# Seven PSUM banks in one pool, each with a list of its uses, and a new order of the calls on all engines

### What is the reference?

```python
def layer0(query, context, Wq, Wk, Wv, Wo, g_q, g_c, g_out):      # H = 16 heads of 32
    q_norm, c_norm = rmsnorm(query, g_q), rmsnorm(context, g_c)
    Q, K, V = q_norm @ Wq, c_norm @ Wk, c_norm @ Wv                # split into heads
    attn = softmax(einsum("bhqd,bhkd->bhqk", Q, K) * 32 ** -0.5)   # with the mask
    out = einsum("bhqk,bhkd->bhqd", attn, V) @ Wo
    return rmsnorm(query + out, g_out)

def layer1(Q, K, V, W_q, W_k, W_v, W_o, w1, b1, w2, b2):          # H = 8 heads of 16
    attn = softmax(einsum("bqhd,bkhd->bhqk", heads(Q @ W_q), heads(K @ W_k)) / 4)
    X = Q + einsum("bhqk,bkhd->bqhd", attn, heads(V @ W_v)) @ W_o
    return relu(X @ w1.T + b1) @ w2.T + b2 + X

x = layer0(x, ctx, ...)          # x: (4, 2048, 512), ctx: (4, 154, 512), all fp32
x = layer1(x, ctx, ctx, ...)
```

### Which lines change?

Banks 0 to 6 become one pool. Each bank has a list of its uses in order, over all stages, the context's included; a matmul into a bank waits for the reader of the use that stands before it in that bank's list, in place of the use two places back in its ring, and values get their banks from the same lists in place of one bank for all. Bank 7 keeps the denominators and the warm-up matmuls. The calls of TensorE, VectorE, ScalarE, GpSimd and of the loads stand in a new order. The calls are otherwise the same ones, with 50 warm-up matmuls in both. The diff is cut: the same replacement of named banks in other functions, and the order of ScalarE, of GpSimd and of all that follows the lines shown, are left out.

```diff
 READER = {
+    "k": {"cs": ("dve_k", "rkr"), **{f"k{m}": ("dve_k", f"ks{m}") for m in range(G0)}, "v": ("act_kv", "v0"),
+          "vr": ("dve_kv", "vr"), "kk": ("dve_k1", "k1l1"), "v1": ("dve_kv1", "v1"), "v1r": ("dve_kv1", "v1r")},
     "f": {"xb": ("act_f", "rb"), **{f"q{m}": ("dve_f", f"qs{m}") for m in range(G0)},
           **{f"m{n}": ("dve_m", f"mx{n}") for n in range(32)}, "mt": ("act_m", "negm")},
     "a": {**{f"s{g}{j}": ("act_a", f"e{g}{j}") for g in range(G0) for j in range(4)},
-          **{f"r{q}": ("act_r", f"er{q}") for q in range(4)}, **{f"y{s}": ("dve_y", f"y{s}") for s in range(C)}},
+          **{f"r{q}": ("act_r", f"er{q}") for q in range(4)}, **{f"o{g}": ("act_e", f"o{g}") for g in range(G0)},
+          **{f"y{s}": ("dve_y", f"y{s}") for s in range(C)}},
     "b": {"rb": ("act_b", "rb"), "q": ("dve_b", "qs"),
           **{f"m{n}": ("dve_m1", f"mx{n}") for n in range(16)}, "mt": ("act_m1", "negm"),
           **{f"s{g}{j}": ("act_s1", f"e{g}{j}") for g in range(G1) for j in range(4)},
-          **{f"r{g}": ("act_r1", f"er{g}") for g in range(G1)}, **{f"xo{m}": ("dve_xo", f"xo{m}") for m in range(C)}},
+          **{f"r{g}": ("act_r1", f"er{g}") for g in range(G1)}, **{f"o{g}": ("dve_o1", f"od{g}") for g in range(G1)},
+          **{f"xo{m}": ("dve_xo", f"xo{m}") for m in range(C)}},
     "c": {**{f"h{f}": ("act_c", f"h{f}") for f in range(C)}, **{f"f{m}": ("dve_c", f"f{m}") for m in range(C)}},
...
 RINGS = {
-    "f": in_order(
-        "f0 q0 q1 q3 q2 m0 m1 m2 m3 m4 m5 m6 m7 m8 m9 m10 m11 m13 m12 m15 m14 m17 m16 m19 m18",
-        "f0 m21 m20 m23 m22 m24 m25 m26 m27 m28 m29 m30 mt m31", "a0 y1 y0 y3 y2",
-        "b0 rb q m1 m0 m2 m3 m4 m5 m6 m7 m8 m9 m11 m10 m13 m12 m15 m14 r0 mt s01 s00 s03 s02",
-        "b0 s11 s10 s13 s12 r1 xo1 xo0 xo3 xo2", "c1 h0 h1 h2 h3 f0 f1 f2 f3"),
-    "b": in_order(
-        "f1 xb q0 q1 q2 m0 q3 m1 m2 m3 m4 m5 m6 m7 m8 m9 m10 m11 m12 m13 m14 m15 m16 m17 m18",
-        "f1 m20 m19 m22 m21 m24 m23 m26 m25 m28 m27 m30 m29 mt m31", "a1 y1 y0 y3 y2",
-        "b1 rb q m1 m0 m3 m2 m4 m5 m6 m8 m7 m10 m9 m12 m11 m13 m14 m15 mt s00 r0 s02 s01 s10",
-        "b1 s03 s12 s11 s13 r1 xo0 xo1 xo2 xo3"),
-    "a": in_order(
-        "a0 r1 r0 r3 r2 s01 s00 s03 s02 s11 s10 s12 s13 s21 s20 s23 s22 s31 s30 s33 s32",
-        "a1 r1 r0 s01 s00 s02 s03 r2 r3 s10 s11 s12 s13 s20 s21 s23 s22 s31 s30 s32 s33",
-        "c0 h1 h0 h3 h2 f1 f0 f2 f3"),
+    "0": in_order(
+        "k0 cs k3", "f0 m1 m7 m13 m17 m22", "f1 xb m1 m7", "a0 r2", "f1 m15 m19", "a0 o0 s22 o2 y3", "b0 q m3 m8 m12",
+        "a1 s30", "b0 r0 s12 o0 xo0", "c0 h1", "b1 m12", "c0 f0", "c1 h2"),
+    "1": in_order(
+        "f0 q0 m3 m9", "k0 vr", "f0 m21 m26 m29 mt", "f1 m6", "a0 r1", "f1 m13", "a0 s03", "f1 m24", "a0 s12",
+        "k0 kk", "a0 s33 y2", "a1 s01 s11", "b0 m0", "a1 o1", "b0 mt s03 s13 o1 xo1", "b1 m0 m5 m10", "c0 h3",
+        "b1 s10 r1 xo0 xo3", "c1 f0"),
+    "2": in_order(
+        "f0 q3 m5 m11 m16", "f1 q2 m5", "a0 r0 s00", "f1 m18 m23 m28 m29", "a0 s30 o3", "a1 r1 s10 o0 s22 s32",
+        "b0 s01", "a1 y2", "b1 rb m3 m7 m13 r0", "c0 f2", "c1 f1"),
+    "3": in_order(
+        "f0 q2 m4 m10 m15 m20 m25", "k0 v1", "f0 m31", "f1 m2 m8", "a0 r3 s01", "f1 m20 m25", "a0 s13", "f1 m30",
+        "a0 s31 y0", "a1 r3", "b0 m1 m6", "a1 s20", "b0 m14", "a1 s33", "b0 s02", "a1 y1", "b0 xo3", "b1 m2", "c0 h2",
+        "b1 s02 s12 o1 xo2", "c1 h1"),
+    "4": in_order(
+        "k0 k0", "f0 xb m2 m8 m14 m18 m23 m27 m30", "f1 m0 q3 m14 m17", "a0 s10", "f1 m26", "a0 s20", "f1 m31 mt",
+        "a1 r2", "b0 rb m2 m7 m11", "a1 s23 o2", "b0 s10", "a1 y3", "c0 h0", "b1 m8 m14 s00", "c0 f3", "c1 f2"),
+    "5": in_order(
+        "k0 k1", "f0 q1", "k0 v", "f0 m19 m24 m28", "f1 q1 m4 m10 m12", "a0 s02", "f1 m22 m27", "a0 s23 s32 y1",
+        "a1 s00 s02 s12", "b0 m4 m9", "a1 s21 s31", "b0 s00", "a1 y0", "b0 xo2", "b1 m1 m6 m11 mt s03 s13", "c0 f1",
+        "c1 h3"),
+    "6": in_order(
+        "k0 k2", "f0 m0 m6 m12", "f1 q0 m3 m9 m11 m16 m21", "a0 s11 s21 o1", "k0 v1r", "a1 r0 s03 s13",
+        "b0 m5 m10 m13 m15", "a1 o3", "b0 s11 r1", "b1 q m4 m9 m15 s01 s11 o0 xo1", "c1 h0 f3"),
 }
 PLACE = {use: (ring, i) for ring, all_uses in RINGS.items() for i, use in enumerate(all_uses)}
...
         psum = [stack.enter_context(nc.psum_tensor(f"bank{i}", [P, T], F32)) for i in range(8)]
-        ring_banks = {"f": psum[0:2], "a": psum[2:4], "b": psum[4:6]}
-        bank_o, bank_d = psum[6], psum[7]
-
-        SUM_BANK, SPREAD_BANK = psum[3], psum[3]
-        K_BANK = (psum[6], psum[7], psum[2], psum[3])
-        XB_BANK, IDLE_BANK = psum[2], psum[5]
-        V_BANK, VR_BANK, KK_BANK, V1_BANK, V1R_BANK = psum[6], psum[7], psum[2], psum[3], psum[7]
+        ring_banks = {ring: [psum[int(ring)]] for ring in RINGS}
+        bank_d = IDLE_BANK = psum[7]
...
         def bank(stage, tile, unit):
             ring, i = PLACE[(stage, tile, unit)]
-            return ring_banks[ring][i % 2]
-
-        def xb_bank(f):
-            return bank("f", f, "xb") if f else XB_BANK
+            return ring_banks[ring][0]
...
             load_vectors()
+            load_context()
+            load_masks()
             load_x(0, 0)
-            load_masks()
-            load_context()
             load_weight("wq", 0)
             load_x(0, 1)
+            for n in range(2):
+                load_weight("wk", n)
             load_weight("wq", 1)
-            for n in range(2):
-                load_weight("wk", n)
+            load_weight("wv", 0)
             load_small("small_k")
+            load_weight("wv", 1)
+            load_x(1, 1)
+            load_small("small_o")
+            load_small("small_v")
+            load_weight("wo", 1)
+            load_x(1, 0)
+            spread_blocks0()
             load_weight("w1", 0)
-            load_weight("wv", 0)
-            load_small("small_v")
-            load_x(1, 0)
-            load_weight("wv", 1)
-            load_weight("wo", 1)
-            load_x(1, 1)
-            spread_blocks0()
             load_weight("wo", 0)
-            load_small("small_o")
             load_small("small_q")
+            for n in range(2):
+                spread_keys0(n)
+            load_weight("w2", 0)
             load_weight("w1", 1)
-            for n in range(3):
-                spread_keys0(n)
-            stack0(0, 0)
+            spread_keys0(2)
+            for n in range(3):
+                stack0(0, n)
+            stack_max0(0)
...
-            for n in range(4):
+            x_lo(0, 3)
+            keys_lo()
+            for n in range(1, 4):
                 weight_lo("wv", n)
-            small_lo("small_k")
-            for n in range(2, 4):
+            for n in range(4):
                 q_scaled(0, n)
-            for n in range(6):
+            for n in range(12):
                 maxima(0, n)
-            keys_lo()
             small_lo("small_v")
-            for n in range(6, 8):
+            for n in range(12, 16):
                 maxima(0, n)
-            mask_columns()
             value_rows_rest()
-            for n in range(8, 22):
+            for n in range(16, 27):
                 maxima(0, n)
             mean_x(1)
+            small_lo("small_q")
+            maxima(0, 27)
+            value_rows1()
+            for n in range(28, 32):
+                maxima(0, n)
             small_lo("small_o")
-            for n in range(22, 24):
-                maxima(0, n)
-            key1_lo()
-            for n in range(24, 27):
-                maxima(0, n)
-            value_rows1()
-            value_rows1_rest()
             q_scaled(1, 0)
-            for n in range(27, 29):
-                maxima(0, n)
-            small_lo("small_q")
-            for n in range(29, 31):
-                maxima(0, n)
-            weight_lo("w1", 0)
-            maxima(0, 31)
+            weight_lo("wo", 0)
             for n in range(1, 3):
                 q_scaled(1, n)
-            weight_lo("wo", 0)
-            maxima(1, 0)
-            weight_lo("wo", 1)
+            for n in range(2):
+                maxima(1, n)
+            small_lo("small_k")
+            for n in range(2, 11):
+                maxima(1, n)
             q_scaled(1, 3)
-            for n in range(1, 23):
+            for n in range(11, 24):
                 maxima(1, n)
             max_rows()
-            for n in range(23, 26):
+            for n in range(24, 27):
                 maxima(1, n)
-            weight_lo("wo", 2)
-            for n in range(26, 28):
+            for n in range(2):
+                weight_lo("w1", n)
+            for n in range(27, 29):
                 maxima(1, n)
+            for n in range(1, 3):
+                weight_lo("wo", n)
+            for n in range(29, 31):
+                maxima(1, n)
+            for n in range(2, 4):
+                weight_lo("w1", n)
+            key1_lo()
+            maxima(1, 31)
             weight_lo("wo", 3)
```

(298 more changed lines are left out.)

523 lines of the change are left out of this document (224 added, 299 removed).

### What does the profiler show before the change?

One profiled execution on the slowest core, in us unless ns is written; L12 is line 12 of the kernel. 1 busy time (PEld: TensorE's weight loads), 2 busy tenths in 40 slices (PEclk: granted clock), 3 DMA queues, 4 the chain that ended last, 5 costly groups with the idle time before them and its releaser, 6 DMA issues.

```text
span 214.9 us, 3430 instructions; the slowest of 8 cores (211.5 to 214.9 us)
## 1 busy us (share of the span) xinstructions
PE 200.2 (93%) x1282; PEld 93.3 (43%) x1282; DVE 149.7 (70%) x284; ACT 106.6 (50%) x187; POOL 60.0 (28%) x69
## 2 busy tenths in 40 slices
PE   5987999999978999899999999999889999999993
PEld 5963945797432222134342222334444442444441
DVE  6498498968857867975516699597898924694231
ACT  2894555750135743733684868737424564144400
POOL 4373206477026000351350005402790000053000
PEclk9996799999999999889999999999999999999999
DMA  5999707846931000480000100000001001002022
GB/s 113 311 302 363 244 20 112 258 105 107 272 57 29 20 0 3 97 197 4 3 0 24 49 3 2 0 3 2 0 12 37 26 3 72 26 2 101 0 98 98
DMA packets 12245, 17.04 MB, mean 79 GB/s; under 512 B 4116, under 2 KB 8516, under 8 KB 12228
## 3 DMA queue, kind: packets, MB, share of 16 engines
q1 hardware_dynamic: 12228, 16.81, 28.3%
HBM read 9.78 MB, written 2.10 MB: 55 GB/s over the span
## 4 chain that ended last, share of the span: by engine, by line
PE 59%; DVE 15%; SPq 7%; DMA 7%; POOL 4%; issue 3%; ACT 3%; DVEq 0%; POOLq 0%; ACTq 0%
PE bank L1332 30%; SPq L395 4%; PE bank L1488 4%; PE bank L1496 4%; PE bank L1512 4%; DMA Qst<-Qs 3%; DMA Ht<-ctx_t 3%; DVE mx L1048 2%; POOL sq L518 2%; SPq L370 2%; PE bank L1450 2%; PE bank L1477 2%; PE bank L1555 2%; PE bank L1596 2%; PE bank L1572 2%
## 5 line engine op out<-in xcount | busy, mean ns | idle before, releaser
L1048 DVE TENSOR_REDUCE mx<-bank 128x2 f32<-128x308 f32 x64 | 28.3, 473 | 9.6 <-PE bank L1450 7.6
L1332 PE MATMUL bank<-AT,WQ 128*128 128x512 f16 x108 | 26.6, 386 | 1.3 <-DVE AT L1037 0.9
L678 ACT ACTIVATE Pr<-bank 128x512 f32<-128x512 f32 x32 | 17.6, 596 | 12.0 <-PE bank L1477 11.9
L534 POOL TENSOR_TENSOR AO<-Ou,AO 128x512 f16<-128x512 f32 x8 | 10.1, 1275 | 45.4 <-ACT AO L705 45.4
L1332 PE MATMUL bank<-HS,W 128*128 128x512 f16 x96 | 22.5, 379 | 0.0
L1332 PE MATMUL bank<-AO,WO 128*128 128x512 f16 x96 | 22.2, 379 | 0.1
L1450 PE MATMUL bank<-Kblk,Qs 128*128 128x308 f16 x64 | 16.9, 299 | 3.0 <-ACT Qs L668 1.6
L542 POOL TENSOR_TENSOR XF<-XF,vectors 128x512 f32<-128x512 f32 x8 | 10.0, 1278 | 29.4 <-DVE AT L1140 29.4
L1354 PE MATMUL bank<-ident 128*128 128x128 f32 x100 | 15.6, 311 | 2.5 <-POOL quad L496 2.5
L1106 DVE TENSOR_REDUCE mx<-bank 128x2 f32<-128x308 f32 x32 | 13.9, 475 | 4.0 <-PE bank L1555 3.8
L1354 PEld LDWEIGHTS bank<-ident 128*128 128x128 f32 x100 | 15.0, 225 | 3.2 <-POOL quad L496 2.5
(11 more groups left out here) (178 smaller groups left out, 360.6 us busy)
## 6 DMA issues: line engine op xcount, KB each, us to landing
Qst<-Qs SPq DMA_DIRECT2D x24, 128.0 KB, 2.5
XF<-xt SPq DMA_DIRECT2D x4, 512.0 KB, 12.0
out<-outb SPq DMA_DIRECT2D x8, 256.0 KB, 2.1
Ou<-wq SPq DMA_DIRECT2D x2, 512.0 KB, 8.0
Pr<-wk SPq DMA_DIRECT2D x2, 512.0 KB, 10.7
XS<-w1t SPq DMA_DIRECT2D x2, 512.0 KB, 11.1
Pr<-wv SPq DMA_DIRECT2D x2, 512.0 KB, 15.4
AO<-wo SPq DMA_DIRECT2D x2, 512.0 KB, 11.7
```

The source lines that it names most:

```text
L534: pool.tensor_tensor(AO[:, 1, m, :], Ou[:, m, :], AO[:, 0, m, :], ALU.subtract).then_inc(pool_o[a], 1)
L678: act.activation(Pr[:, 4 * (g % 2) + j, :], bank("a", a, f"s{g}{j}")[:, :], ACT.Exp).then_inc(act_a[a], 1)
L1048: dve.tensor_reduce(mx[:, s, 4 * m + 2 * half:4 * m + 2 * half + 2], bank("f", f, f"m{n}")[:, 0:UNIT].rearrange("p (h k) -> p h k", h=2), ...
L1332: ins = pe.matmul(dst, lhs(p, c), rhs(q, c), start=c == 0 and n == 0, stop=c == chunks - 1 and n == len(PASSES) - 1)
```

### What were the times without the change?

| | us |
|---|---|
| median of 3 runs | 216.53 (215.87 to 233.6) |
| the profiled execution's own time | 216.6 |
| its span on the slowest core, and on the fastest | 214.9, 211.5 |
| TensorE matmuls busy | 200.2 (93%) |
| VectorE busy | 149.7 (70%) |
| ScalarE busy | 106.6 (50%) |
| GpSimd busy | 60.0 (28%) |

### What was predicted before the run?

The prediction took the two-bank ring to pace tile 0's maxima and TensorE to be the bound behind the denominators' transpose: 216.5 - 7.5 + 1.5 - 1 = 209.5 us, 8 times in 10 between 204.5 and 215.5 us.

### What happened to the run time?

The kernel now needs 6.5% less time.

| | before | after |
|---|---|---|
| median, us | 216.2 (4 runs) | 202.7 (4 runs: 201.55 to 205.3) |
| span, slowest and fastest core, us | 214.9, 211.5 | 201.8, 197.5 |
| matmuls, and their busy time, us | 1282, 200.2 | 1282, 187.1 |
| VectorE busy, us | 149.7 | 149.2 |

The ratio is 0.935 (95% interval 0.929 to 0.941): 6.5% faster, 13.5 us by the medians. The medians are of all four runs, and the ratio leaves out one slow run on each side (233.6 and 205.3 us). The forecast was 209.5 us, with a range of 204.5 to 215.5 us: the right direction, but half of the size.

The account below looks back on a forecast made before the run.

Parts of the forecast that it names:

- behind the projection TensorE is the bound, nothing is missing there: Behind the denominators' transpose TensorE was taken as fully busy; free choice of banks was given 1 us for small gaps of other stretches.
- 21.00 us of 21: TensorE's busy time in the 21 us from 129 us on, the prediction's ground for calling TensorE the bound there.
- 7.5 us less in tile 0's maxima: Tile 0's 32 score maxima, paced by the two-bank ring, were to shrink from 23.9 to 16.4 us with seven banks.
- 1.5 given back: Tile 1's maxima: some 3 us more VectorE work, set against 9.6 us of idling before, counted as 1.5 us lost.
- an unchanged start: VectorE's work ahead of the first maximum was taken as nearly the same, only its order and that of loads changing.
- 79.6 was forecast: The denominators' transpose, at 85.6 us before, was to come near 79.6 us.
- the 16.4 us of the forecast: Time for tile 0's 32 maxima in one stretch: 32 times 0.447 us plus 2 us for small VectorE steps.
- The five small steps: About five small VectorE steps between tile 0's maxima, such as a weight's split of 0.68 us, together near 2 us.
- The 0.447 us for one reduction: Cost of one score maximum on VectorE where they run back to back, from 6.70 us for 15.
- The feared other side: Context's keys ahead of most queries delay the start 6 us, and a lower clock costs 1.7 us: near 217 us.
- the stretch at 0.84: Dense fp32 matmuls from 86 to 97 us before, at a granted clock of 0.84; a repeat would cost 1.7 us.

### Why was the prediction right in its direction and wrong in its size?

The main cause of the measured 6.5% is the new order of calls on a pool of banks that is wide enough for it, and about half of the gain lies where the prediction saw none. By the medians of the eight cores the first projection (tile 0, layer 0) starts at 83.3 instead of 90.5 us, and from there to the last matmul it takes 112.8 instead of 119.1 us. With the pool and the old order the kernel took 215.36 us (ratio 0.994), with the new order and only two banks for the score maxima 223.66 us (1.030), with both the order and the pool 202.7 us (0.935). With the new order only up to the projection it took 210.77 us (0.972), and the rest of the order brought it to 0.935.

- **The step that failed: "behind the projection TensorE is the bound, nothing is missing there", with 1 us for the gain.** It is the mis-sized term. On core 3, which has the same clock in both kernels, the time from the projection's first matmul to the last of all fell from 119.1 to 112.5 us, 6.6 us, with the clock at its full level in both. The prediction took the busy share, 21.00 us of 21, for the least that the work needs. The same stretch shows that it is not: 638 matmuls were busy 115.54 us before, and 636 are busy 109.39 us now. A call of eight fp32 matmuls on 32 rows of the array counts as 0.99 us of busy time, as long as one of eight on 128 rows does, and a busy time also holds short waits: three fp16 matmuls are recorded with 0.81 us though the next group starts after 0.65 us, so 0.16 us of a wait behind them counts as busy. The Trainium skill ("Perfetto Trace Analysis", Identifying the Most-Contended Engine) says that the busy share of matmuls is no good measure of closeness to the peak because they are pipelined. The trace agrees: the share was 97% in both kernels, over 119.1 and over 112.5 us.
- **What was in those 6.6 us.** 1.5 us only moved: the transposition of tile 1's maxima, with the wait behind it, now stands ahead of the projection, where it takes 0.6 us. The other 5 us come from the order behind the projection: with the new order up to the projection and the old one behind it, cores at the full clock took 117.6 us. The largest single piece of them is the 32-row fp32 matmuls that add the remaining keys to the values. With one bank for all values' sums a group had to be read out before the next began, so each call of 8 matmuls ran alone, in 0.99 us. With a bank for each group two calls of different rows are neighbours, and 16 matmuls take 1.02 us. This happens twice behind the projection (3.98 to 2.04 us) and once ahead of it. With the three pairs taken apart, each call took 1.00 us again and 2.2 us of the time came back on core 3; the kernel took 204.14 us (ratio 0.943), not clear of the change by the intervals alone. The Trainium skill ("TensorEngine Tiling (Array Packing)", Key Properties) says that tiles of the array work independently and can run matmuls in parallel. The trace agrees, and two neighbouring calls of layer 1 that use the same tiles take 1.85 us for 16 matmuls. The Trainium skill ("TensorEngine Tiling (Array Packing)", Gotcha 1) says that tiles on different rows cannot use the same bank at the same time. In the change the two calls write two banks; no run here has them in one. The other pieces are small, and were summed from the timeline and not tested by a run: the first queries of layer 1 for tile 1 without their gaps (1.2 us), tile 1's scores without waiting for a bank or an exponential (0.8).
- **The front came out right in its sum, by luck.** Forecast were 7.5 us less in tile 0's maxima, 1.5 given back and an unchanged start, thus 6 us. Measured on core 3: the denominators' transpose came 5.8 us earlier (82.7 to 76.9 us), of which 1.1 us are an earlier start, 4.3 us the maxima of tile 0 (23.4 to 19.0 us) and 0.4 us what follows them. On the slowest cores it came at 79.0 us where 79.6 was forecast, though their clocks differ. With the new order and its lists in front alone the projection started 6.4 us earlier by the median of the cores.
- **The errors inside it.** The 32 maxima of tile 0 shrank from 23.9 to 19.8 us on the slowest cores (32.6 to 52.4 us), not to the 16.4 us of the forecast (whose terms add up to 16.3). The five small steps took the 2 us that were forecast, but VectorE still stood idle for 4.6 us, since the seven banks do not remove all waits: TensorE does the values' remainder and a query in between and waits 1.5 us for ScalarE to read the values' bank. Against that stood the earlier start (2.8 us on the slowest cores), and tile 1's maxima lost next to nothing. The 0.447 us for one reduction was not the engine's own pace either, as below.
- **The feared other side did not come.** The keys ahead of most queries did not delay the start, and the granted clock of the slowest core was 0.992, against 0.976 before. That fp32 matmuls as such bring the lower clock, as the prediction read the stretch at 0.84, does not hold: core 3 ran the same matmuls before, from 84 to 94 us, at a granted 1.00. A lower clock is not out of the world: with other lists of banks the same order took 207.65 us, because one list put a use behind a bank that ScalarE reads late; TensorE then waited 3.2 to 4.9 us, and a stretch at the lower clock followed on seven of eight cores.

What stays open: the gain ahead of the projection was not divided by experiment between the maxima's banks and the start; only the paired call in it was taken apart (0.9 us on each core). The run with two banks also narrowed the choice for all else, so that its 21 us above the change are not the price of the maxima's ring alone, and the new order with the old rings was not run. The old order was run on the pool with one set of lists only, made by a rule; as the lists were worth 5 us under the new order, its 0.6% is a figure for those lists.

### What carries over to other kernels?

Before a stretch is called bound by an engine with a busy share of 100%, look at what it is busy with: matmuls of a quarter of the rows, each alone because one bank holds their sums, leave time that more banks can give back. A wider pool of buffers was worth little under the order made for the narrow one (0.6% here, with lists made by a rule), and the order made for the wide pool lost 3% when its maxima had two banks; judge and change the two together. Look at who reads a bank last before another use is put behind it: one bad neighbour made TensorE wait 3 to 5 us and brought a lower clock on seven of eight cores. And compare stretches on cores with the same granted clock in them: one stretch of 3.4 us at the lower level can hide a gain of 1.7 us.

### What did the runs show of the hardware that was not expected?

- Sixteen fp32 matmul records on 32 x 32 tiles, eight on one group of rows and eight on another into two banks, take 1.02 us, nearly as short as eight alone (0.99 us). Sixteen of which eight use the same tiles as the other eight take 1.85 us.
- A VectorE reduction of 128 x 308 from PSUM, back to back, took 0.44 to 0.46 us on the ring of two banks and 0.39 us after the change: 16 in 6.25 us, in VectorE's timeline of core 3 after the change, against 16 in 7.29 us in that of core 3 before, where no idle time is shown either. With the new order but two banks for the maxima it was 0.45 us again (7 in 3.16 us on core 3).

```profile
147.36 6.25 DVE L1121 TENSOR_REDUCE mx<-bank 128x2 f32<-128x308 f32 x16
```

```profile
63.45 7.29 DVE L1048 TENSOR_REDUCE mx<-bank 128x2 f32<-128x308 f32 x16
```

A row without idle time in it can thus still be paced by what feeds it, with some 0.06 us in each instruction.
